# A graph attention layer with residual layer norm on one core: s spread through memory, and the value table written without GpSimd

## The chip, the cores and the metric

One core of one Trainium2 chip runs the whole program as one launch. The metric is the device time of one execution in microseconds (us). TensorE, VectorE, ScalarE and GpSimd are called PE, DVE, ACT and POOL, as in the profile; SP is the engine that only issues DMAs here.

## The reference, cut to what matters

```python
# x: (8192, 128) f32, adj: (8192, 8192) int32 of 0 and 1, W: (128, 128), a: (256, 1)
Wh = x @ W
s, t = Wh @ a[:128, 0], Wh @ a[128:, 0]
e = s[:, None] + t[None, :]
e = where(e > 0, e, 0.2 * e)
e = where(adj > 0, e, -9e15)
h = softmax(e, axis=1) @ Wh
x = x + elu(h)
out = (x - mean(x, -1)) / sqrt(var(x, -1) + 1e-5)
```

## The kernel before, in words

The exponential of a leaky sum falls apart into products. Where s + t > 0 the weight is exp(s) exp(t), elsewhere exp(0.2 s) exp(0.2 t). So the kernel keeps a table V of values for each of 64 chunks of 128 columns: Wh times q1 = exp(t) and Wh times q2 = exp(0.2 t), both scaled, each of the two as a float16 upper half and a float16 remainder (lower half). V[:, c, 0] and V[:, c, 1] are the halves for q1, V[:, c, 2] and V[:, c, 3] those for q2. PE multiplies masks of zeros and ones with these tables. Rows are worked in 16 groups (`NG`) of 512 (`GROUP`), and for each group the 64 chunks come in 16 slabs (`SLABS`) of four chunks (`SC`). A slab of the adjacency matrix is 1 MB.

**The head of the program.** PE turns each x group (`turn_x`, L980), ACT copies it to SBUF (L430), PE projects it with W and the two vectors of a (`project_x`, L992), and DVE and ACT each copy half of the result into `wh` (L638, L439), DVE taking a largest value for each group (L644). The column of s is needed by everybody as a row that stands on all partitions, `s_row`. For that ACT and DVE copy the s column into `s_cols` (L438, L637), PE turns it broadcast over 128 columns (`turn_s`, L1003), four matrices per group, and ACT copies the result (`keep_s`, L444). SP loads the 16 x groups into four buffers, then the first four slabs (L285). These loops are hardware loops.

**Between head and slabs.** DVE and POOL reduce the largest values (L655 to L670, L345). ACT turns two slabs into bytes (`normalize`, L467), then takes the exponentials q1 and q2 (L479, L480), DVE scales them (L672, L673) and stores the path flag (L702). ACT, having read the flag (L280), issues the next slab (`load_next`, L285) and begins the values. PE meanwhile sums all 64 chunks of `wh` for a mean (L1037).

**Row group 0.** In slab m, ACT writes the upper halves for q1 (`high_values`, four activations, L493), compares two chunks of s and t (L501), and normalizes slab m + 2. POOL writes the upper halves for q2, 16 instructions in a row (L352). DVE writes both lower halves (`low_values`, eight instructions, L682, after waits for `high_act` and `high_pool`), ANDs turned mask and comparison (`split`, L731), compares two chunks of the next slab (L718), packs slab m + 2 (L712), and takes the rest (L739). PE at step n turns the packed mask n (L1044) once `neg_ready` says that DVE has ended slab n - 2, then makes the products of slab n - 2 (L1054, L1057).

**Row groups 1 to 15** leave the values out. The accumulators of group g - 1 are read within group g: on ACT by `evacuate` (L520), which stands in its program behind the comparison of slab 3 of group g, and on DVE by `combine` (L747), which stands ahead of its slab 2. PE's first products of group g overwrite an accumulator, so each of the four waits for `mix_ready` from `combine`. The normalization lead of ACT stays at two slabs until slab 21 of the whole program (`up_to`, `NORM_RAMP`), and its order is: comparison of slab n, normalization of slab n + 2.

The order of work on each engine is the program's own. ACT issues the slab loads, each as two DMAs; SP issues x, the first slabs, mask transposes and the last stores.

Of the kernel before, what the change touches and what calls it, by code (L numbers as in the profile page):

```python
# [22 lines left out]
def gat_kernel(nc, x, adj, W, a, out):  # L23
# [13 lines left out]
    TB = 4  # L37
# [17 lines left out]
    with ExitStack() as ctx:  # L55
# [41 lines left out]
        leaky = s_row  # L97
        spare = sb("spare", [P, 1], F32)
# [7 lines left out]
        s_cols = [sb(f"s_cols{k}", [P, RB], F32) for k in range(2)]  # L106
# [53 lines left out]
        psT = [ps(f"psT{k}", [P, GROUP], F32) for k in range(TB)]  # L160
# [38 lines left out]
        p_srow = [psT[2 * k + 1][:, :] for k in range(2)]  # L199
# [19 lines left out]
        s_cols_dve = sem("s_cols_dve")  # L219
        s_cols_act = sem("s_cols_act")  # L220
# [12 lines left out]
        high_pool = sem("high_pool")  # L233
# [57 lines left out]
        def _(sp):  # L291
            def load_x(b, k, first):
                if not first:
                    sp.wait_ge(xt_ready, b * XR + k - XR + 1)
                sp.dma_start(x_nat[k], x_rows[:, bass.ds((b * XR + k) * RB, RB), :]).then_inc(x_landed[k], 16)

            for k in range(XR):
                load_x(0, k, True)
            with sp.Fori(1, NG // XR) as b:
                for k in range(XR):  # L300
                    load_x(b, k, False)

            for n in range(RING):
                load_slab(sp, n)
# [27 lines left out]
        def _(pool):  # L332
# [15 lines left out]
            pool.wait_ge(qs_ready, 2)  # L348

            def high_values(m):  # L350
                cs = slice(m * SC, (m + 1) * SC)
                nc.gpsimd.tensor_tensor(V[:, cs, 2, :], wh[:, cs, 0:C1],  # L352
                                        q2[:, cs].unsqueeze(2).broadcast_to([P, SC, C1]), ALU.mult
                                        ).then_inc(high_pool, 1)

            for m in range(VQ):
                high_values(m)
# [63 lines left out]
        def _(act):  # L421
# [4 lines left out]
            def turn_x(g, k):  # L426
                act.wait_ge(xt_ready, g + 1)
                if not (type(g) is int and g < 2):
                    act.wait_ge(wh_ready, g - 1)
                nc.scalar.copy(x_t[k][:, :], p_xt[k]).then_inc(xt_copied, 1)  # L430

            def keep_wh(g, k):

                act.wait_ge(wh_ready, g + 1)
                if not (type(g) is int and g < 2):
                    act.wait_ge(srow_ready, g - 1)
                half = p_wh[k][1].rearrange("p (c w) -> p c w", w=CW)
                nc.scalar.copy(s_cols[k][:, 2:4], half[:, :, D + 1]).then_inc(s_cols_act, 1)  # L438
                nc.scalar.copy(wh[:, bass.ds(g * RB + 2, 2), :], half).then_inc(wh_act, 1)  # L439

            def keep_s(g, k):

                act.wait_ge(srow_ready, g + 1)
                nc.scalar.copy(s_row[:, bass.ds(g * GROUP, GROUP)], p_srow[k]).then_inc(srow_copied, 1)  # L444

            turn_x(0, 0)
            turn_x(1, 1)
            keep_wh(0, 0)
            for g in range(2, 4):
                turn_x(g, g % 2)  # L450
                keep_wh(g - 1, 1 - g % 2)
                keep_s(g - 2, g % 2)
            with act.Fori(2, NG // 2) as b:
                for k in range(2):
                    turn_x(2 * b + k, k)
                    keep_wh(2 * b + k - 1, 1 - k)
                    keep_s(2 * b + k - 2, k)
            keep_wh(NG - 1, 1)
            keep_s(NG - 2, 0)
            keep_s(NG - 1, 1)  # L460

# [44 lines left out]
            act.wait_ge(srow_copied, NG)  # L506
# [32 lines left out]
            def group(g, first):  # L539

                for m in range(SLABS):
# [63 lines left out]
            with act.Else():  # L605
                act.wait_ge(high_pool, VQ)
                general_group(0)
                with act.Fori(1, NG - 1) as g:
                    general_group(g)
                for r in range(RB):  # L610
                    general_rows((NG - 1) * RB + r)
                load_res(NG - 1)
                last_group(NG - 1)

        @block.vector
        def _(dve):
# [11 lines left out]
            nc.vector.tensor_copy(w_in[:, D:D + 1], p_srow[0][:, 1:2]).then_inc(wt_copied, 1)  # L628
            nc.vector.tensor_copy(w_in[:, D + 1:CW], p_srow[0][:, 0:1]).then_inc(wt_copied, 1)

            def keep_wh(g, k):

                dve.wait_ge(wh_ready, g + 1)
                if not (type(g) is int and g < 2):
                    dve.wait_ge(srow_ready, g - 1)
                half = p_wh[k][0].rearrange("p (c w) -> p c w", w=CW)
                nc.vector.tensor_copy(s_cols[k][:, 0:2], half[:, :, D + 1]).then_inc(s_cols_dve, 1)  # L637
                nc.vector.tensor_copy(wh[:, bass.ds(g * RB, 2), :], half).then_inc(wh_dve, 1)  # L638

            def largest_wh(g):  # L640
# [3 lines left out]
                nc.vector.tensor_reduce(gmax[:, bass.ds(g, 1)], wh[:, bass.ds(g * RB, RB), 0:D], AX.XY, ALU.max,  # L644
                                        apply_absolute_value=True).then_inc(gmax_ready, 1)

            keep_wh(0, 0)
            keep_wh(1, 1)
            largest_wh(0)
            with dve.Fori(1, NG // 2) as b:  # L650
                for k in range(2):
                    keep_wh(2 * b + k, k)
                    largest_wh(2 * b + k - 1)
# [22 lines left out]
            def low_values(m):  # L676

                dve.wait_ge(high_act, m + 1)
                dve.wait_ge(high_pool, m + 1)
                for c in range(m * SC, (m + 1) * SC):  # L680
                    for k, q in ((0, q1), (2, q2)):
                        ins = nc.vector.scalar_tensor_tensor(V[:, c, k + 1, :], wh[:, c, 0:C1], q[:, c:c + 1],  # L682
                                                             V[:, c, k, :], ALU.mult, ALU.subtract)
# [19 lines left out]
            dve.wait_ge(srow_copied, NG)  # L703
# [69 lines left out]
            def group(g, first, last=False):  # L773
                for m in range(SLABS):
# [10 lines left out]
                    elif not last:  # L785
                        compare(g + 1, 0, 0)
# [3 lines left out]
                    if first and m == 0:  # L790
# [162 lines left out]
            with dve.Else():  # L953

                dve.wait_ge(high_pool, VQ)
# [13 lines left out]
        def _(pe):  # L969
# [3 lines left out]
            def turn_x(b, i):  # L973

                g, k = b * XR + i, i % 2
                pe.wait_ge(x_landed[i], 16 * (b + 1))
                if not (type(g) is int and g < 2):
                    pe.wait_ge(xt_copied, g - 1)
                for r in range(RB):
                    ins = nc.tensor.transpose(p_xt[k][:, r * P:(r + 1) * P], x_nat[i][:, r, :], ident[:, :])  # L980
                ins.then_inc(xt_ready, 1)

            def project_x(g, k):
# [196 lines left out]
```

## Time and profile before

| | us |
|---|---|
| median of 3 runs | 1055.78 (1055.59 to 1056.04) |
| profiled execution | 1056.57 |
| its span | 1054.7 |
| PE, DVE, ACT, POOL busy | 1022.3, 822.8, 899.9, 180.8 |

The span is the time from the first to the last instruction of the trace. Busy time of PE is that of its matmuls; a busy PE is not one at its peak.

### The profile page before, as it was taken

What the parts mean: (1) busy time and instruction counts of PE and PEld (TensorE: products, weight loads), DVE (VectorE), ACT (ScalarE), POOL (GpSimd) and SP (SyncE); (2) the same over time, 40 slices, a digit from 0 to 9 for tenths busy, and PEclk for the clock granted to TensorE, in tenths of its full rate; (3) what the DMA queues carried; (4) which work ended last, traced back from release to release, by engine and by line L of the source; (5) the groups of instructions that cost most, each with busy time, mean ns of one, the idle gap of its engine ahead of it and who ended that gap; (6) DMA issues with size and microseconds to landing.
All of it is one profiled execution on the core that took longest, in us unless ns stands there. A gap on an engine that the chain in (4) does not pass through costs nothing.

```text
span 1054.7 us, 32587 instructions
## 1 busy us (share of the span) xinstructions
PE 1022.3 (97%) x13251; PEld 964.4 (91%) x13251; DVE 822.8 (78%) x2284; ACT 899.9 (85%) x1082; POOL 180.8 (17%) x201
## 2 busy tenths in 40 slices
PE   8968899999999999999999999999999999999995
PEld 8968899999999999999999999999999999999995
DVE  4699988777777877777878787787787777787875
ACT  6799799898989898998988889898988899898851
POOL 0230012120212112021211211021121202121121
PEclk9989999999999999999999999999999999999998
DMA  5777689999999999999999999999999999999930
GB/s 150 258 256 235 224 307 363 265 307 299 343 282 289 305 329 302 314 293 315 301 326 314 298 286 293 315 315 302 332 272 307 302 305 316 281 324 296 297 67 13
DMA packets 226148, 297.89 MB, mean 282 GB/s; under 512 B 70224, under 2 KB 94928, under 8 KB 226000
## 3 DMA queue, kind: packets, MB, share of 16 engines
q10 hardware_dynamic: 153872, 272.47, 86.4%
q1 hardware_dynamic: 72128, 23.35, 10.5%
q8 instruction: 105, 1.72, 0.7%
q14 instruction: 43, 0.35, 0.1%
HBM read 276.89 MB, written 4.19 MB: 267 GB/s over the span
## 4 chain that ended last, share of the span: by engine, by line
PE 89%; DVE 8%; issue 1%; ACT 1%; ACTq 0%; DMA 0%; POOL 0%; DVEq 0%; POOLq 0%
PE acc L1057 43%; PE acc L1054 40%; DVE values L682 4%; PE psT L1044 3%; PE acc L992 1%; DVE scratch L739 1%; DVE scratch L731 1%; PE psT L980 1%; DVE packed L712 1%; DVE x_sign L718 1%; PE psT L1003 1%; DMA a_in<-in_L_gnn_a_dram 0%; ACT mask L467 0%; ACTq L285 0%; DVE shared L739 0%
## 5 line engine op out<-in xcount | busy, mean ns | idle before, releaser
L1057 PE MATMUL acc<-values,shared 128*128 128x129 f16 x7680 | 888.7, 221 | 0.0
L1054 PE MATMUL acc<-values,shared 128*128 128x258 f16 x3840 | 887.0, 272 | 0.0
L1057 PEld LDWEIGHTS acc<-values,shared 128*128 128x128 fp8e4 x7680 | 748.7, 97 | 50.4
L467 ACT ACTIVATE mask<-slabs 128x2048 uint8<-128x2048 int32 x256 | 488.9, 1912 | 83.8 <-DVE shared L712 73.8
L1054 PEld LDWEIGHTS acc<-values,shared 128*128 128x128 fp8e4 x3840 | 377.1, 98 | 0.0
L501 ACT ACTIVATE x_sign<-s_row,steep_t 128x512 uint8<-128x512 f32 x512 | 339.1, 712 | 11.8 <-DVE scratch L731 5.7
L718 DVE TENSOR_SCALAR x_sign<-s_row,neg_t 128x512 uint8<-128x512 f32 x512 | 273.7, 576 | 0.0
L731 DVE SCALAR_TENSOR_TENSOR shared<-psT,x_sign 128x256 int32<-128x256 int32 x256 | 96.8, 419 | 167.1 <-PE psT L1044 166.0
L712 DVE SCALAR_TENSOR_TENSOR shared<-mask 128x256 int32<-128x256 int32 x236 | 99.3, 421 | 0.0
L383 POOL TENSOR_TENSOR scratch<-mean_wh,empty 128x512 f32<-128x512 f32 x15 | 15.6, 1042 | 473.7 <-DVE rden L761 473.7
L739 DVE SCALAR_TENSOR_TENSOR shared<-psT,shared 128x256 int32<-128x256 int32 x256 | 95.6, 414 | 0.0
L731 DVE SCALAR_TENSOR_TENSOR shared<-shared,x_sign 128x256 int32<-128x256 int32 x224 | 86.7, 428 | 1.0
L739 DVE SCALAR_TENSOR_TENSOR shared<-shared 128x256 int32<-128x256 int32 x224 | 84.2, 417 | 0.0
L1057 PE MATMUL acc<-values,scratch 128*128 128x129 f16 x512 | 61.7, 226 | 0.0
L1054 PE MATMUL acc<-values,scratch 128*128 128x258 f16 x256 | 61.7, 279 | 0.0
L1057 PEld LDWEIGHTS acc<-values,scratch 128*128 128x128 fp8e4 x512 | 51.2, 100 | 4.0
L1044 PE MATMUL psT<-ident_h,shared 128*128 128x128 f16 x496 | 54.6, 219 | 0.0
L682 DVE SCALAR_TENSOR_TENSOR values<-shared,q,values 128x129 f16<-128x129 f32 x128 | 43.1, 409 | 3.0 <-ACT values L493 3.0
L747 DVE SCALAR_TENSOR_TENSOR scratch<-acc,alpha,scratch 128x129 f32<-128x129 f32 x60 | 20.8, 351 | 28.0 <-ACT rest_part L520 28.0
L389 POOL TENSOR_TENSOR scratch<-scratch,numbers 128x512 f32<-128x512 f32 x15 | 15.6, 1041 | 146.7 <-ACT scratch L528 146.7
L1044 PEld LDWEIGHTS psT<-ident_h,shared 128*128 128x128 f16 x496 | 35.0, 98 | 0.4
L520 ACT ACTIVATE scratch<-acc,beta 128x129 f32<-128x129 f32 x60 | 23.0, 383 | 13.3 <-PE acc L1057 13.3
(104 smaller groups left out, 505.9 us busy)
## 6 DMA issues: line engine op xcount, KB each, us to landing
slabs<-in_adj_dram ACTq DMA_DIRECT2D x504, 512.0 KB, 8.4
x_sign<-in_x_dram SPq DMA_DIRECT2D x16, 256.0 KB, 2.9
slabs<-in_adj_dram SPq DMA_DIRECT2D x8, 512.0 KB, 7.7
scratch<-in_x_dram ACTq DMA_DIRECT2D x16, 256.0 KB, 6.0
out_dram<-scratch ACTq DMA_DIRECT2D x15, 256.0 KB, 9.8
shared<-shared SPq DMA_TRANSPOSE x112, 8.7
out_dram<-scratch SPq DMA_DIRECT2D x4, 64.0 KB, 1.8
w_in<-in_L_gnn_W_dram ACTq DMA_DIRECT2D x1, 64.0 KB, 2.1
```

Of the source, the lines that this page charges most:

```text
L467: nc.scalar.activation(mask[n % MB], slab[n % RING], ACT.Sign).then_inc(mask_ready, 1)
L501: ins = nc.scalar.activation(above[m % IB][:, c * GROUP:(c + 1) * GROUP], s_row[:, g * GROUP:(g + 1) * GROUP], ACT.Relu, bias=steep_t[:, m ...
L520: nc.scalar.activation(part[:, r, :], acc[r][:, k * C1:(k + 1) * C1], ACT.Copy, scale=factor[:, bass.ds(g * RB + r, 1)]).then_inc(part_rea ...
L682: ins = nc.vector.scalar_tensor_tensor(V[:, c, k + 1, :], wh[:, c, 0:C1], q[:, c:c + 1], V[:, c, k, :], ALU.mult, ALU.subtract)
L712: nc.vector.scalar_tensor_tensor(packed[pack_slot(n)], high, 1, low, ALU.logical_shift_left, ALU.bitwise_or).then_inc(pack_ready, 1)
L718: ins = nc.vector.tensor_scalar(above[m % IB][:, c * GROUP:(c + 1) * GROUP], s_row[:, g * GROUP:(g + 1) * GROUP], neg_t[:, c0 + c:c0 + c + ...
L731: nc.vector.scalar_tensor_tensor(sides(pos_words(g, n % PB))[:, q], turned_mask(n), SIDE_BITS[q], sides(above_words[n % IB])[:, q], ALU.bi ...
L739: ins = nc.vector.scalar_tensor_tensor(sides(neg_words(g, n % PB))[:, q], turned_mask(n), SIDE_BITS[q], sides(pos_words(g, n % PB))[:, q], ...
L747: nc.vector.scalar_tensor_tensor(mix[:, r, :], acc[r][:, 0:C1], alpha[:, bass.ds(g * RB + r, 1)], neg_part[:, r, :], ALU.mult, ALU.add).th ...
L1044: ins = nc.tensor.transpose(turned[(pe_turns(n) - 1) % TB][:, c, :], packed[pack_slot(n)].bitcast(F16)[:, c * P:(c + 1) * P], ident_h[:, :])
L1054: mm(acc[r][:, 0:2 * C1], pos[:, at:at + P], values_of[:, 0:2, :], start=start, stop=False, skip_group_check=True)
L1057: ins = mm(acc[r][:, 2 * C1:3 * C1], neg[:, at:at + P], values_of[:, k, :], start=False, stop=stop and k == 3, skip_group_check=True)
```

## The change

The s row is no longer made by PE and ACT for each group. Only group 0 is: `turn_s` runs once. When `wh` is complete, PE turns the 64 s columns at once into a tile of 64 x 128, ACT copies it (`s_lines`), SP stores it to a tensor in memory and, when that has landed, reads groups 1 to 15 of it back with a broadcast over 128 partitions (3.9 MB). DVE waits for it (`srow_landed`) ahead of the first comparison for group 1, ACT at the start of group 1. The loops of the head are unrolled, and SP issues one slab load behind each four x loads. ACT normalizes slab 1 behind the exponentials, not ahead. ACT writes the upper halves for both q1 and q2, eight activations per slab; POOL writes none (`WIDE_Q` is empty). DVE writes all lower halves as before. PE sums 32 of the 64 chunks for the mean ahead of the slabs and four in each of eight steps; the mean is taken at slab 15. The turned masks have three PSUM buffers for four.

```diff
-    TB = 4
+    TB = 3
+        WIDE_Q = range(0)
+        s_lines = sb("s_lines", [NC, P], F32)
+        s_line = nc.dram_tensor("s_line", (NC, P), F32)
...
 # SP
+            for g in range(NG):
+                if g >= XR:
+                    sp.wait_ge(xt_ready, g - XR + 1)
+                sp.dma_start(x_nat[g % XR], x_rows[:, g * RB:(g + 1) * RB, :]).then_inc(x_landed[g % XR], 16)
+                if g % XR == XR - 1:
+                    load_slab(sp, g // XR)
+
+            sp.wait_ge(lines_ready, 1)
+            sp.dma_start(s_line[:, :], s_lines[:, :]).then_inc(lines_stored, 16)
+            sp.wait_ge(lines_stored, 16)
+            rest_of_s = s_line[RB:NC, :].rearrange("c p -> (c p)").unsqueeze(0).broadcast_to([P, N - GROUP])
+            sp.dma_start(s_row[:, GROUP:N], rest_of_s).then_inc(srow_landed, 16)
...
 # POOL
-            for m in range(VQ):
-                high_values(m)
+            with pool.If(path_of(pool) == 1):
+                pool.wait_ge(qs_ready, 2)
+                for m in WIDE_Q:
...
 # ACT, head
-                nc.scalar.copy(s_cols[k][:, 2:4], half[:, :, D + 1]).then_inc(s_cols_act, 1)
...
+            for g in range(2, NG):
+                turn_x(g)
+                if g == 3:
+                    act.wait_ge(srow_ready, 1)
+                    nc.scalar.copy(s_row[:, 0:GROUP], p_srow).then_inc(srow_copied, 1)
+                keep_wh(g - 1)
+            keep_wh(NG - 1)
+            act.wait_ge(lines_turned, 1)
+            nc.scalar.copy(s_lines[:, :], p_lines).then_inc(lines_ready, 1)
...
-            for m in range(AHEAD):
-                normalize(m)
-
+            normalize(0)
             act.wait_ge(bias_ready, 2)
             nc.scalar.activation(q1[:, :], neg_t[:, :], ACT.Exp, bias=stat[:, T_NEG], scale=-1.0).then_inc(q_ready, 1)
             nc.scalar.activation(q2[:, :], neg_t[:, :], ACT.Exp, bias=stat[:, T_NEG_LEAK], scale=-LEAK).then_inc(q_ready, 1)
+            normalize(1)
...
 # ACT, high_values
-                for c in range(m * SC, (m + 1) * SC):
-                    ins = nc.scalar.activation(V[:, c, 0, :], wh[:, c, 0:C1], ACT.Copy, scale=q1[:, c:c + 1])
-                ins.then_inc(high_act, 1)
...
+                    for k, q in ((0, q1), (2, q2)):
+                        for c in range(m * SC, (m + 1) * SC):
+                            ins = nc.scalar.activation(V[:, c, k, :], wh[:, c, 0:C1], ACT.Copy, scale=q[:, c:c + 1])
+                        ins.then_inc(high_act, 1)
...
 # DVE, low_values
-                dve.wait_ge(high_act, m + 1)
-                dve.wait_ge(high_pool, m + 1)
...
+                for k, q in enumerate((q1, q2)):
+                    dve.wait_ge(high_act, 2 * m + k + 1)
...
+                        for c in range(m * SC, (m + 1) * SC):
+                            ins = nc.vector.scalar_tensor_tensor(V[:, c, 2 * k + 1, :], wh[:, c, 0:C1], q[:, c:c + 1],
+                                                                 V[:, c, 2 * k, :], ALU.mult, ALU.subtract)
...
 # PE, head
-                turn_x(0, i)
-                project_x(i - 1, (i - 1) % 2)
-                turn_s(i - 2, i % 2)
...
+            for g in range(2, NG):
+                turn_x(g)
+                project_x(g - 1)
+                if g == 2:
+                    turn_s()
+            project_x(NG - 1)
...
+            nc.tensor.transpose(p_lines, wh[:, :, D + 1], ident[:, :]).then_inc(lines_turned, 1)
+            pe.wait_ge(srow_copied, 1)
+
+            EARLY_SUMS = NC // 2
...
 # PE, step
-                if n == 3:
-                    pe.wait_ge(mean_taken, 1)
+                if n < SLABS and EARLY_SUMS + (n - AHEAD) * SC < NC:
+                    sum_values(range(EARLY_SUMS + (n - AHEAD) * SC, EARLY_SUMS + (n - AHEAD + 1) * SC))
```

## Rows read from the trace of the kernel before

**Rows 1.** Windows: length, each engine's busy us (instructions), granted clock, DMA share, GB/s

```profile
60.00:80.00 20.00, 17.99 (x203) 15.97 (x201) 20.00 (x61) 20.00 (x33) 2.40 (x3) 0.88 0.79 258
200.00:300.00 100.00, 100.00 (x1326) 94.41 (x1324) 79.73 (x217) 88.48 (x96) 21.14 (x22) 1.00 1.08 308
```

**Rows 2.** Chain that ended last, end of the head: start, length, what

```profile
32.20 0.44 PE psT L1003 x4
32.64 0.44 PE psT L980 x4
...
34.41 0.91 PE acc L992 x8
```

**Rows 3.** Timeline, between head and slabs: start, length, engine, line, tiles, count, idle before

```profile
36.74 3.72 ACT L467 ACTIVATE mask<-slabs 128x2048 uint8<-128x2048 int32 x2
...
38.22 0.14 DVE L664 TENSOR_SCALAR stat<-stat 128x1 f32<-128x1 f32 x1
...
40.35 0.34 ACT L479 ACTIVATE q<-neg_t,stat 128x64 f32<-128x64 f32 x1
...
42.32 0.15 DVE L702 CAST narrow<-stat 128x1 int32<-128x1 f32 x1
...
43.44 2.14 ACTq L285 DMA_DIRECT2D slabs<-in_adj_dram  x2
...
45.62 0.78 ACT L493 ACTIVATE values<-shared,q 128x129 f16<-128x129 f32 x2 [4.70 <-issue]
```

**Rows 4.** Timeline of ACT: one slab of row group 0

```profile
104.77 1.29 ACT L493 ACTIVATE values<-shared,q 128x129 f16<-128x129 f32 x4
105.94 1.33 ACT L501 ACTIVATE x_sign<-s_row,steep_t 128x512 uint8<-128x512 f32 x2
...
107.17 1.91 ACT L467 ACTIVATE mask<-slabs 128x2048 uint8<-128x2048 int32 x1
...
108.97 1.29 ACT L493 ACTIVATE values<-shared,q 128x129 f16<-128x129 f32 x4
```

**Rows 5.** Timeline of DVE: lower halves of slabs 0, 2 and 3

```profile
47.03 7.80 DVE L682 SCALAR_TENSOR_TENSOR values<-shared,q,values 128x129 f16<-128x129 f32 x8 [3.04 <-ACT values L493]
...
66.24 2.19 DVE L682 SCALAR_TENSOR_TENSOR values<-shared,q,values 128x129 f16<-128x129 f32 x8
...
70.80 2.19 DVE L682 SCALAR_TENSOR_TENSOR values<-shared,q,values 128x129 f16<-128x129 f32 x8
```

**Rows 6.** Timeline of POOL: the upper halves for q2

```profile
45.25 17.15 POOL L352 TENSOR_TENSOR values<-shared,q 128x516 f16<-128x516 f32 x16 [7.21 <-issue]
```

**Rows 7.** Timelines of ACT, DVE and PE where row group 0 ends

```profile
130.29 0.38 PE L1044 MATMUL psT<-ident_h,packed 128*128 128x128 f16 x4 [0.51 <-DVE scratch L739]
...
133.01 0.37 ACT L520 ACTIVATE scratch<-acc,beta 128x129 f32<-128x129 f32 x1 [3.28 <-PE acc L1057]
133.27 0.36 ACT L520 ACTIVATE rest_part<-acc,alpha 128x129 f32<-128x129 f32 x1
...
134.97 1.11 DVE L747 SCALAR_TENSOR_TENSOR scratch<-acc,alpha,scratch 128x129 f32<-128x129 f32 x4
...
135.46 0.22 PE L1044 MATMUL psT<-ident_h,packed 128*128 128x128 f16 x1 [1.11 <-DVE scratch L747]
```

**Rows 8.** Windows around PE's idle stretch: columns as in rows 1

```profile
52.00:54.00 2.00, 0.16 (x2) 0.00 (x0) 2.00 (x3) 2.00 (x3) 2.00 (x3) 1.00 0.91 298
...
56.00:58.00 2.00, 0.00 (x0) 0.00 (x0) 2.00 (x3) 2.00 (x3) 2.00 (x2) 0.50 0.84 273
...
64.00:65.00 1.00, 1.00 (x11) 0.86 (x10) 1.00 (x4) 1.00 (x3) 0.00 (x0) 0.62 0.52 96
```

**Rows 9.** Timeline of PE: where the slabs begin

```profile
59.20 0.58 PE L1044 MATMUL psT<-ident_h,packed 128*128 128x128 f16 x4 [7.04 <-DVE scratch L739]
```

**Rows 10.** DMA issues of the page: size, us from issue to landing

```profile
x_sign<-in_x_dram SPq DMA_DIRECT2D x16, 256.0 KB, 2.9
slabs<-in_adj_dram SPq DMA_DIRECT2D x8, 512.0 KB, 7.7
```

More of the change, by code:

```diff
@@ L97, in gat_kernel, with prods @@
         leaky = s_row
+        def prods(m):
+            return [v_words[:, (m + 2) * QW + k * SC * C1:(m + 2) * QW + (k + 1) * SC * C1]
+                    .rearrange("p (c w) -> p c w", w=C1) for k in range(2)]
         spare = sb("spare", [P, 1], F32)
@@ L157, in gat_kernel @@
         rstd = sb("rstd", [P, RB], F32)
-        psT = [ps(f"psT{k}", [P, GROUP], F32) for k in range(TB)]
+        psT = [ps(f"psT{k}", [P, GROUP], F32) for k in range(4)]
         turned = [psT[k][:, 0:GROUP // 2].bitcast(F16).rearrange("p (c m) -> p c m", c=SC) for k in range(TB)]
@@ L198, in gat_kernel @@
         p_xt = [psT[2 * k][:, :] for k in range(2)]
-        p_srow = [psT[2 * k + 1][:, :] for k in range(2)]
+        p_srow = psT[1][:, :]
+        p_lines = acc[0][0:NC, 0:P]
         p_mean = psT[3][:, 0:D]
@@ L424, in _, with turn_x, keep_wh @@
                           allow_slow_non_contiguous=True).then_inc(w_in_landed, 16)
-            def turn_x(g, k):
+            def turn_x(g):
                 act.wait_ge(xt_ready, g + 1)
-                if not (type(g) is int and g < 2):
+                if g >= 2:
                     act.wait_ge(wh_ready, g - 1)
-                nc.scalar.copy(x_t[k][:, :], p_xt[k]).then_inc(xt_copied, 1)
-            def keep_wh(g, k):
+                nc.scalar.copy(x_t[g % 2][:, :], p_xt[g % 2]).then_inc(xt_copied, 1)
+            def keep_wh(g):
                 act.wait_ge(wh_ready, g + 1)
-                if not (type(g) is int and g < 2):
-                    act.wait_ge(srow_ready, g - 1)
-                half = p_wh[k][1].rearrange("p (c w) -> p c w", w=CW)
-                nc.scalar.copy(s_cols[k][:, 2:4], half[:, :, D + 1]).then_inc(s_cols_act, 1)
[L439 to L460, printed above, removed]
+                half = p_wh[g % 2][1].rearrange("p (c w) -> p c w", w=CW)
+                nc.scalar.copy(wh[:, g * RB + 2:(g + 1) * RB, :], half).then_inc(wh_act, 1)
+            turn_x(0)
+            turn_x(1)
+            keep_wh(0)
+            for g in range(2, NG):
[7 more added lines that the diff above has]
+            nc.scalar.copy(s_lines[:, :], p_lines).then_inc(lines_ready, 1)
             def normalize(n):
@@ L643, in largest_wh @@
                 dve.wait_ge(wh_act, g + 1)
-                nc.vector.tensor_reduce(gmax[:, bass.ds(g, 1)], wh[:, bass.ds(g * RB, RB), 0:D], AX.XY, ALU.max,
+                nc.vector.tensor_reduce(gmax[:, g:g + 1], wh[:, g * RB:(g + 1) * RB, 0:D], AX.XY, ALU.max,
                                         apply_absolute_value=True).then_inc(gmax_ready, 1)
[L647 to L653, printed above, removed]
+            keep_wh(0)
+            for g in range(1, NG):
+                keep_wh(g)
+                largest_wh(g - 1)
             largest_wh(NG - 1)
@@ L789, in group @@
                     rest(g, n)
-                    if first and m == 0:
+                    if first and m == SLABS - 1:
                         take_mean()
@@ L972, in _, with turn_x @@
             pe.wait_ge(consts_ready, 3)
[L973 to L977, printed above, removed]
+            def turn_x(g):
+                pe.wait_ge(x_landed[g % XR], 16 * (g // XR + 1))
+                if g >= 2:
                     pe.wait_ge(xt_copied, g - 1)
                 for r in range(RB):
-                    ins = nc.tensor.transpose(p_xt[k][:, r * P:(r + 1) * P], x_nat[i][:, r, :], ident[:, :])
+                    ins = nc.tensor.transpose(p_xt[g % 2][:, r * P:(r + 1) * P], x_nat[g % XR][:, r, :], ident[:, :])
@@ L1005, in turn_s @@
                 ins.then_inc(srow_ready, 1)
             nc.tensor.transpose(p_wh[0][0][:, 0:D], w_in[:, 0:D], ident[:, :]).then_inc(wt_ready, 1)
-            turn_x(0, 0)
+            turn_x(0)
             pe.wait_ge(wt_copied, 1)
-            mm(p_srow[0][:, 0:2], w_t[:, :], a_in[:, :], start=True, stop=True).then_inc(wt_ready, 1)
-            turn_x(0, 1)
+            mm(p_srow[:, 0:2], w_t[:, :], a_in[:, :], start=True, stop=True).then_inc(wt_ready, 1)
+            turn_x(1)
             pe.wait_ge(wt_copied, 3)
-            project_x(0, 0)
@@ L1015, in _ @@
-            for i in range(2, XR):
-                turn_x(0, i)
-                project_x(i - 1, (i - 1) % 2)
-                turn_s(i - 2, i % 2)
-            with pe.Fori(1, NG // XR) as b:
-                for i in range(XR):
-                    turn_x(b, i)
-                    project_x(b * XR + i - 1, (i - 1) % 2)
-                    turn_s(b * XR + i - 2, i % 2)
-            project_x(NG - 1, 1)
-            turn_s(NG - 2, 0)
-            turn_s(NG - 1, 1)
+            project_x(0)
@@ L1151, in _ @@
             with pe.Else():
+                sum_values(range(EARLY_SUMS, NC))
                 pe.wait_ge(ones_col, 2)
```

97 lines of the change are left out of this document (46 added, 51 removed).

## The prediction

> **What bounds the kernel now.** I read the windows first. From 200 us on PE is busy in all of its 100 us and no other engine is: 79.7 for DVE, 88.5 for ACT [rows 1]. A change in the first row group is worth exactly what it moves the moment from which PE runs without a gap. Between 60 and 80 us DVE and ACT are both full and PE is not [rows 1], so group 0 is paced by one of these two. The timelines say which. DVE takes 70.80 - 66.24 = 4.56 us per slab [rows 5]; ACT takes 108.97 - 104.77 = 4.20 [rows 4] and so runs ahead. Before slab 2 DVE is far slower: eight lower halves take 7.80 us at slab 0, where they take 2.19 later [rows 5], and POOL's upper halves run from 45.25 to 62.40 [rows 6]. The last view is that of the seam between groups 0 and 1: PE begins its last step of group 0 at 130.29, ACT's `evacuate` waits 3.28 us for PE, and PE begins group 1 at 135.46 after 1.11 us idle [rows 7]. That 135.46 is the mark to compare with; behind it the program is the same.
>
> **The head.** Each x group put a chain of `turn_s` 0.44, `turn_x` 0.44 and `project_x` 0.91 on PE, and the last ended at 34.41 + 0.91 = 35.32 [rows 2]. The turns of s of groups 1 to 13 stood ahead of that end and go: 13 x 0.44 = 5.7 us, so 29.6. The copies of s on ACT and both engines' small copies lay beside PE and are worth nothing of their own. What is late next could be x: an x load takes 2.9 us to land, SP may reissue a buffer after its turn, some 4 x 1.35 - 0.44 = 5.0 us before need, and now three slabs of two 512 KB each stand ahead of some x loads. Eight such DMAs in a row take a median of 7.7 us each to land [rows 10]. A slab of 1.05 MB takes 3.4 us at the 308 GB/s of a full DMA [rows 1]. The bounds: 0 if the slabs hide, and 2 x 3.4 = 6.8 if the second and third are wholly added. A slab and an x load behind it, 3.4 + 2.9 against 5.0, would be 1.3 late, and later groups then have that much more time; part of the slab passes while SP still issues the x load, so I take half, 0.6: the head ends at 30.2. Unrolling and static addresses I cost at nothing; PE's chain hides them.
>
> **Between head and slabs.** Before, ACT began to normalize 1.42 us after the end of the head, did two (3.72), and the exponentials began at 40.35, 5.03 us after it [rows 2, 3]. Now it copies its half of `wh`, waits for one turn on PE and copies `s_lines`: I put 1.5 us for these, the same as the two s copies they replace (below it is the single copy, about 0.8, above it perhaps 2.5). One normalization of 1.86 follows, so the exponentials begin at +3.35, that is 33.55. The biases are no later: L664 ended 3.04 us after the head's end [rows 3]. The second normalization fits behind the exponentials while DVE works 42.47 - 40.35 = 2.1 us on to the flag, and costs 0.15. From the exponentials to the first upper half it was 45.62 - 40.35 = 5.27 us, 2.14 of it two DMA issues [rows 3]; nothing in these issues changes, and I keep them. ACT's first value starts at 33.55 + 5.27 + 0.15 = 39.0, against 45.62: 6.6 us won. SP's broadcast may share the issue path then; bounds -1.5 to +2.
>
> **Row group 0.** POOL's work leaves and with it the slow lower halves. From slab 0 to slab 2 DVE took 66.24 - 47.03 = 19.2 us, and 9.1 at its later pace, so some 10 us are won there if DVE stays the bound [rows 5]. It does not. ACT's slab is four values 105.94 - 104.77 = 1.17, two comparisons 107.17 - 105.94 = 1.23, one normalization 1.80, 4.20 together [rows 4]. Four more values bring it to 5.37, over DVE's 4.56. PE needs 135.46 - 1.11 - 130.29 = 4.06 per step [rows 7] and, in eight steps, 8 more f32 products for the mean, 0.9 by the same count in L992 [rows 2]: 4.96, still hidden under 5.37. So ACT paces the group: 39.0 + 0.3 for the two factors + 16 x 5.37 = 125.2.
>
> The cover that is gone is ACT's lead. Before, it had done its comparisons for slabs 16 to 19 and waited for PE at the seam [rows 7]. Now it comes to group 1 at 125.2 with four comparisons (4 x 0.61 x 2 = 4.9) and three normalizations (5.4) in its program ahead of `evacuate`: 135.5. From the first `evacuate` to both parts are 0.62 us, and from `combine` to PE 135.46 - 134.97 = 0.49 [rows 7]: with a handover, 1.15. PE's first product of group 1 starts at 136.65. Mark to mark that is 1.2 us later than before. The 6.6 us won ahead of the slabs and the 10 won on DVE are eaten.
>
> PE itself could have been there sooner: its last step of group 0 starts once DVE has packed slab 17 and ended slab 15, about 1.3 us behind ACT's last normalization (between 0 and the 2.4 that DVE's slab has beside the lower halves), so at 126.5, and ends at 130.6. From there to 136.65 it is idle, 6.1 us.
>
> **The clock in that gap.** PE stopped soon after 52.0, the granted clock was 1.00 until 54 and 0.50 at 56 to 58 (1.2 GHz) [rows 8]. It resumed at 59.20 after 7.04 us idle [rows 9], and the window 64:65 with its mean of 0.62 puts the return to 2.4 GHz near 64.76 [rows 8]: 5.5 us at half speed, while 1.11 us idle at the seam brought none. A gap of 6.1 us is nearer to 7.04 than to 1.11, and it now stands at the point from which PE is the bound, so the half-speed stretch is paid in full: half of it, 0 to 2.8 us. The early gap cost nothing because DVE was behind it; this one has no cover. I take 2.0, somewhat under 5.5 / 2, as the return may come sooner. The Trainium skill, "TensorE: Matmul & The Clock Gate" (Part 1, What's actually happening), says that the slow clock is the default and that sustained activity releases it; by that, the gap before group 1 would be paid at its end. The trace agrees in rows 8.
>
> **The spread.** 3.9 MB are needed by ACT and DVE only when slab 16 is compared, some 85 us after they are issued at about 35. Group 0 had a DMA share of 0.79 at 60 to 80 [rows 1] and asks less now (5.37 us per MB for 4.56). I cost it at nothing; if that cover is gone, slabs 4 to 6 come late. The slabs have ACT's lead of three normalizations (16 us) in between. Three PSUM buffers for masks cost nothing: PE already waits for the rest of slab n - 2 ahead of turning n, which frees the third one back. The mean moves off PE's way and nobody waits. In the head the wait `srow_copied` of PE has only the early sums behind it.
>
> **Sum.** +1.2 + 2.0 = +3.2 us. The profiled execution of 1056.57 would become 1059.8; it lies 0.8 above the median of 1055.78, so the median becomes 1059.0.
>
> **The rivals.**
> A, *the clock stays up in the gap*, or returns at once. For it: 1.11 us brought no fall, and the grant at 52 to 54 was still full [rows 7, 8]. Against it: 6.1 us is far longer than that. Then +1.2: 1057.0.
> B, *ACT's added halves are cheaper, not slower in the end*. The same 129 elements from PSUM follow each other at 133.27 - 133.01 = 0.26 [rows 7], against 1.17 / 4 = 0.29. If eight in a row kept 0.255, a slab would be 5.05, and 16 of them give 5.1 us: with the clock still falling, 3.2 - 5.1 = -1.9, so 1053.9. It decides on the other side of 1055.78 once a slab takes ACT less than 5.37 - 3.2 / 16 = 5.17. Against it: the value rows themselves never show that pace.
> C, *DMA lateness*. The broadcast, on SP's queue, holds back slab 4 to 6 on ACT's, or the three early slabs hold back x. For it: x comes every 1.35 us now with slabs between, and there are 3.9 MB more in the stretch up to 50. At x's half bound less what is in the sum, 3.4 - 0.6 = 2.8 us more: 1061.8. The Trainium skill, "DMA: Bandwidth & Descriptors" (Queues, rings and completion order), has each DMA engine alternate between its queues packet by packet; no run here shows how large packets of a broadcast share with the slabs' 2 KB rows. By it the slabs would slow but not stop.
> D, *it does what it is said to do*: ACT isn't the bound, the lead suffices and the seam follows DVE. The two terms at the front, 6.6 + 10, then shorten all: 1039. It needs 4.56 or less per slab from an engine that took 4.20 with half of the values; next to excluded.
>
> **From numbers to chances.** Main case 0.50, own range 1057.6 to 1060.6 (clock term 0.5 to 2.8, x 0 to 1.2). A 0.22, B 0.10, C 0.15, D 0.03. About 0.2%, 2.1 us, is what a measurement of this kernel can tell from no change. Slower by more: main but 0.05, C, 0.02 of A, 0.62. Faster by more: half of B and D, 0.08. Within: 0.30. The range 1054.0 to 1062.5 takes in A, B's middle and most of C.
>
> **What would show it.** Right: head's last L992 ends near 30; ACT's first L493 near 39; L682 eight in some 2.2 us or stretched by waits for ACT, never 7.8; slab pace 5.4 in group 0 with ACT full and DVE idle before L682 for ACT L493; L520 near 135.5 with nearly no wait for PE; PE waiting some 6 us for DVE L747 ahead of 136.7, then a granted clock of 0.50 for 2 to 5 us. Wrong: ACT waiting for slabs at L467, a slab pace under 5.17, L520 still waiting for PE, or a first row of group 1 ahead of 134.

## The result, and the profile after

The changed kernel takes 1060.68 us (median of 5 runs, 1060.21 to 1062.18), the kernel before 1056.04 beside it (5 runs). The ratio is 1.0044 with a 95% interval of 1.0033 to 1.0054: 4.6 us slower, forecast 3.2. The profiled execution has a span of 1059.4 (before 1054.7) and a time of 1061.19.

These are windows of the changed kernel, with the columns of [rows 1]. The first and the last are the stretches of that group; the third takes in the seam, the change from row group 0 to row group 1.

```profile
60.00:80.00 20.00, 19.74 (x243) 18.54 (x241) 18.31 (x56) 20.00 (x41) 0.00 (x0) 1.00 0.60 203
100.00:120.00 20.00, 14.71 (x192) 13.36 (x190) 18.30 (x57) 20.00 (x45) 0.00 (x0) 1.00 0.58 187
120.00:140.00 20.00, 11.35 (x140) 10.19 (x138) 14.43 (x41) 20.00 (x32) 0.00 (x0) 0.88 0.81 268
200.00:300.00 100.00, 100.00 (x1326) 94.38 (x1324) 78.19 (x215) 89.76 (x102) 17.98 (x19) 1.00 1.08 295
```

ACT (fourth engine) is full for the whole of group 0, POOL is empty, and DVE has slack. PE is nearly full too between 60 and 80 us (19.74), where products for the mean stand in its steps, but ACT waits for nobody between its first value and `evacuate`. From 200 us on PE is full at a granted clock of 1.00, as before. So the loss lies ahead of that, and it can be read at one mark: PE's first turn of group 1, at 135.46 before [rows 7].

The timeline of the changed kernel: start, length, engine, line, tiles, count, idle before. First its head and what follows, answering [rows 2, 3].

```profile
20.14 0.66 PE L988 MATMUL psT<-ident,x_sign 128*128 128x128 f32 x4 [2.66 <-DMA x_sign<-in_x_dram]
...
26.48 0.66 PE L988 MATMUL psT<-ident,x_sign 128*128 128x128 f32 x4 [0.79 <-DMA x_sign<-in_x_dram]
...
30.96 2.00 PE L998 MATMUL acc<-w_in,x_t 128*128 128x130 f32 x16
...
35.93 0.35 ACT L479 ACTIVATE q<-neg_t,stat 128x64 f32<-128x64 f32 x1
...
39.52 1.28 ACTq L296 DMA_DIRECT2D slabs<-in_adj_dram  x2
...
40.85 0.70 ACT L502 ACTIVATE values<-shared,q 128x129 f16<-128x129 f32 x2 [2.53 <-issue]
...
42.17 2.31 DVE L689 SCALAR_TENSOR_TENSOR values<-shared,q,values 128x129 f16<-128x129 f32 x8 [2.45 <-ACT values L502]
```

The head ends at 32.96 (35.32 before), ACT's values begin at 40.85 (45.62), and DVE's lower halves of slab 0 take 2.31 us (7.80 before [rows 5]). Then one slab of ACT and the seam, answering [rows 4, 7].

```profile
46.53 0.39 ACT L502 ACTIVATE values<-shared,q 128x129 f16<-128x129 f32 x1
...
50.10 1.90 ACT L469 ACTIVATE mask<-slabs 128x2048 uint8<-128x2048 int32 x1
51.90 0.39 ACT L502 ACTIVATE values<-shared,q 128x129 f16<-128x129 f32 x1
...
127.06 0.72 ACT L510 ACTIVATE x_sign<-s_row,steep_t 128x512 uint8<-128x512 f32 x1
...
137.35 0.36 ACT L529 ACTIVATE scratch<-acc,beta 128x129 f32<-128x129 f32 x1
...
138.51 0.27 PE L1044 MATMUL psT<-ident_h,packed 128*128 128x128 f16 x1 [6.01 <-DVE scratch L754]
```

ACT's slab takes 51.90 - 46.53 = 5.37 us. It leaves group 0 at 127.06 and reaches `evacuate` at 137.35; it waits for nobody there. PE waits for the accumulators (for DVE's `combine`, which waits for ACT's `evacuate`) for 6.01 us and begins at 138.51, 3.05 later than before. The windows behind it (columns as above) show the granted clock, answering [rows 8]:

```profile
136.00:138.00 2.00, 0.00 (x0) 0.00 (x0) 0.00 (x0) 2.00 (x6) 0.00 (x0) 0.50 1.03 389
...
141.00:142.00 1.00, 1.00 (x10) 0.87 (x8) 0.11 (x1) 1.00 (x3) 0.00 (x0) 0.50 0.72 270
142.00:143.00 1.00, 1.00 (x15) 0.91 (x13) 1.00 (x4) 1.00 (x2) 0.00 (x0) 0.96 0.19 61
```

PE runs at half speed (1.2 GHz) from 138.51 to about 142.1. From the mark to the end of the span are 1059.4 - 138.51 = 920.89 us, before 1054.7 - 135.46 = 919.24. The whole loss is therefore 3.05 at the mark and 1.65 behind it, 4.7 between the two profiled executions. The DMA rows of the page, answering [rows 10], with the spread:

```profile
x_sign<-in_x_dram SPq DMA_DIRECT2D x16, 256.0 KB, 4.6
slabs<-in_adj_dram SPq DMA_DIRECT2D x8, 512.0 KB, 6.0
s_row<-s_line SPq DMA_DIRECT2D x1, 3840.0 KB, 12.7
```

### The profile page after: what moved, and what is told of

The parts are those of the page before. It is cut to its first block, busy times and chain, and to the rows that moved or that the text cites. A ratio compares the mean times of both kernels' runs of the same rounds, so it can differ in the third digit from the quotient of the medians.

```text
span 1059.4 us, 32233 instructions
## 1 busy us (share of the span) xinstructions
PE 1017.0 (96%) x13192; PEld 959.0 (91%) x13192; DVE 817.3 (77%) x2268; ACT 908.9 (86%) x1116; POOL 163.5 (15%) x185
## 4 chain that ended last, share of the span: by engine, by line
PE 87%; ACT 8%; DMA 2%; issue 1%; ACTq 1%; DVE 1%; SPq 0%; POOL 0%; POOLq 0%
PE acc L1057 43%; PE acc L1054 40%; ACT mask L469 3%; PE psT L1044 3%; ACT values L502 3%; ACT x_sign L510 2%; DMA x_sign<-in_x_dram 1%; ACTq L296 1%; PE acc L998 1%; PE psT L988 1%; DMA a_in<-in_L_gnn_a_dram 0%; ACT scratch L592 0%; ACT scratch L590 0%; DVE scratch L905 0%; SPq L296 0%
## 5 line engine op out<-in xcount | busy, mean ns | idle before, releaser
L469 ACT ACTIVATE mask<-slabs 128x2048 uint8<-128x2048 int32 x256 | 488.9, 1911 | 83.7 <-DVE shared L719 71.9
L502 ACT ACTIVATE values<-shared,q 128x129 f16<-128x129 f32 x128 | 39.2, 400 | 2.5 <-issue 2.5
L689 DVE SCALAR_TENSOR_TENSOR values<-shared,q,values 128x129 f16<-128x129 f32 x128 | 36.6, 348 | 4.1 <-ACT values L502 2.4
## 6 DMA issues: line engine op xcount, KB each, us to landing
s_row<-s_line SPq DMA_DIRECT2D x1, 3840.0 KB, 12.7
```

The costliest lines, as they stand in the source:

```text
L469: nc.scalar.activation(mask[n % MB], slab[n % RING], ACT.Sign).then_inc(mask_ready, 1)
L502: ins = nc.scalar.activation(V[:, c, k, :], wh[:, c, 0:C1], ACT.Copy, scale=q[:, c:c + 1])
L689: ins = nc.vector.scalar_tensor_tensor(V[:, c, 2 * k + 1, :], wh[:, c, 0:C1], q[:, c:c + 1], V[:, c, 2 * k, :], ALU.mult, ALU.subtract)
```

## The experiments

Ten kernels were run, 4 to 11 executions of each, with the kernel before beside them (its medians were 1055.83 to 1056.15, and each ratio is to the median of its own rounds). The first five columns of numbers are of the profiled execution. "Mark" is PE's first turn of group 1, "rest" is span minus mark, which is 919.2 to 919.3 where the clock stayed up at the seam and nothing was lost behind it.

| run | head ends | first value | mark | PE idle before | rest | median | ratio (95%) |
|---|---|---|---|---|---|---|---|
| before | 35.3 | 45.62 | 135.46 | 1.11 | 919.2 | 1056.04 | 1 |
| changed | 33.0 | 40.85 | 138.51 | 6.01 | 920.9 | 1060.68 | 1.0044 (1.0033 to 1.0054) |
| e1 | 33.7 | 41.56 | 133.88 | 1.37 | 919.3 | 1054.08 | 0.9980 (0.9971 to 0.9989) |
| e2 | 34.3 | 44.59 | 142.36 | 6.02 | 921.9 | 1065.90 | 1.0091 (1.0075 to 1.0106) |
| e3 | 33.9 | 41.80 | 139.34 | 0.51 | 919.3 | 1059.87 | 1.0035 (1.0022 to 1.0049) |
| e4 | 34.0 | 41.88 | 135.76 | 2.26 | 924.5 | 1058.05 | 1.0020 (1.0011 to 1.0029) |
| e5 | 29.5 | 37.54 | 135.17 | 6.01 | 920.9 | 1057.88 | 1.0014 (1.0005 to 1.0023) |
| e6 | 31.7 | 39.59 | 127.46 | 3.18 | 920.8 | 1051.51 | 0.9958 (0.9945 to 0.9972) |
| e7 | 30.0 | 37.88 | 126.00 | 3.42 | 921.2 | 1049.17 | 0.9930 (0.9917 to 0.9944) |
| e8 | 28.8 | 36.69 | 123.95 | 2.16 | 921.1 | 1046.94 | 0.9914 (0.9900 to 0.9927) |
| e9 | 29.8 | 37.65 | 125.23 | 2.16 | 921.0 | 1047.64 | 0.9917 (0.9903 to 0.9930) |
| e10 | 28.6 | 36.68 | 123.52 | none | 919.3 | 1043.96 | 0.9884 (0.9869 to 0.9899) |

The head's end is scattered: kernels with the same head ended it between 31.7 and 34.0 (changed, e1, e3, e4, e6), in part by the landing of x. With x loaded first PE waits for no x load behind its first group and still ended between 28.6 and 30.0 (e5, e7 to e10): four turns of x that begin near 8.7 us take 1.06 us in e7 and 0.60 in e8, and no run here shows what decides that. A profiled execution can so lie a microsecond or two off its median; "rest" doesn't have that scatter.

**e1, the new head with the old division of the values.**

```diff
 # POOL
+            pool.wait_ge(qs_ready, 2)
+            for m in range(VQ):
+                ...
+                nc.gpsimd.tensor_tensor(V[:, cs, 2, :], ...).then_inc(high_pool, 1)
...
 # ACT
-                    for k, q in ((0, q1), (2, q2)):
+                    for k, q in ((0, q1),):
...
 # DVE
+                dve.wait_ge(high_pool, m + 1)
...
```

> The changed head (s through memory, unrolled loops, slabs between x loads) with the old division of the values: POOL writes the upper halves for q2, ACT only those for q1. Theory (ACT's pace and the seam cost, the head alone gains): the first upper half on ACT stays near 40.9 us and slab pace goes back to DVE's 4.56 from slab 2 on, with lower halves of slab 0 again near 7.8 us; PE's first turn of group 1 comes near 130.7 (before 135.5, changed 138.5), the gap ahead of it is near 1.1 us, the granted clock stays 1.00, and the time is 4 to 5 us under that of the kernel before, some 1051.5. Rival (the head's own edits, such as the sums of the mean inside the steps or the broadcast, cost time that the head's gain hides): 1054 or more.

Measured: 1.9 us under before, not 4 to 5. The seam and the clock were as the theory has them, but the mark came at 133.88, not 130.7. The head and ACT's first value were 0.7 us later than expected (41.56 for 40.9); what else was late is shown by the timelines of DVE and POOL in e1.

```profile
44.79 8.43 DVE L689 SCALAR_TENSOR_TENSOR values<-shared,q,values 128x129 f16<-128x129 f32 x8 [4.36 <-POOL values L369]
...
64.42 2.18 DVE L689 SCALAR_TENSOR_TENSOR values<-shared,q,values 128x129 f16<-128x129 f32 x8
...
43.63 17.20 POOL L369 TENSOR_TENSOR values<-shared,q 128x516 f16<-128x516 f32 x16 [7.35 <-issue]
```

DVE waited 4.36 us, in the end for POOL's first product, which began only 7.35 us after POOL's last instruction, though its factors had been ready since 37.9. ACT's four values were written at 42.85, so the last 1.9 us of that wait are POOL's alone. Before, the same stretch is there, 7.21 us of "issue" [rows 6], but ACT's values, written at 47.0, came last [rows 5]. I had taken ACT for the engine that holds DVE back in e1 too. So the new head alone is a gain, but POOL's late start caps it.

The time is that of the rival (1054 or more), so its reason has to be looked at as well. DVE reaches slab 2 at 64.42, 1.8 us ahead of before (66.24), the mark is 1.6 ahead, and the rest is 919.3. The missing gain is therefore lost ahead of slab 2 and not by the sums in the later steps or behind the seam.

**e2, the new division of the values in the kernel before.**

```diff
-            for m in range(VQ):
-                high_values(m)          # POOL
...
 # ACT
-                for c in range(m * SC, (m + 1) * SC):
-                    ins = nc.scalar.activation(V[:, c, 0, :], ..., scale=q1[:, c:c + 1])
-                ins.then_inc(high_act, 1)
+                for k, q in ((0, q1), (2, q2)):
+                    for c in range(m * SC, (m + 1) * SC):
+                        ins = nc.scalar.activation(V[:, c, k, :], ..., scale=q[:, c:c + 1])
+                    ins.then_inc(high_act, 1)
...
```

> The kernel before with the division of the values alone changed: ACT writes all upper halves, POOL none. Theory: ACT's first upper half stays at 45.6 us, its slab takes 5.37, evacuate begins at 45.6 + 0.3 + 86 + 10.3 = 142.2, PE's first turn of group 1 at 143.3 (before 135.5), after some 6 us idle and with the granted clock at 0.50 for 2 to 5 us behind it: 7.8 + 1 to 2.7, so some 1065.5. Rival (losing POOL's lock on DVE is worth what it seems, and the added activations hide): at or under 1056.

Measured: 1065.90, 10 us slower, with the mark at 142.36. The timelines of ACT and PE in e2:

```profile
120.46 0.69 ACT L483 ACTIVATE values<-shared,q 128x129 f16<-128x129 f32 x2
...
125.84 0.69 ACT L483 ACTIVATE values<-shared,q 128x129 f16<-128x129 f32 x2
...
141.21 0.36 ACT L510 ACTIVATE scratch<-acc,beta 128x129 f32<-128x129 f32 x1
...
142.36 0.26 PE L1031 MATMUL psT<-ident_h,packed 128*128 128x128 f16 x1 [6.02 <-DVE scratch L735]
```

Again 5.38 us per slab, an unhindered `evacuate`, 6.02 us of idle PE. This division is the loss, and the head of the change hides half of it. DVE's lower halves of slab 0 take 2.32 us here, so the slow ones of before (7.80) go with POOL's work and not with the head. The half speed lasted longer behind the mark than in the changed kernel, to about 148.3 (5.9 us for 3.6), and cost 2.7 (921.9 against 919.2).

**e3, PE kept busy in the gap.** 24 spare products whose result nobody reads.

```diff
+                        if start and taken is not None and turns == SLABS + AHEAD and r == 0:
+                            pe.wait_ge(mean_taken, 1)
+                            for _ in range(24):
+                                mm(p_mean, ones[:, :], ident[:, :], start=True, stop=True)
```

> The changed kernel with 24 spare f32 products on PE (5.5 us, into the bank that held the mean, read by nobody) in its idle stretch ahead of the first product of group 1. Theory (half speed behind the gap costs 1.7 us of the 4.7): PE's first turn of group 1 stays at 138.5, the granted clock stays 1.00 between 134 and 143, and the time falls by 1.6 us, to some 1059.0. Rival (the clock costs nothing of its own, as other engines set the pace there): same time as the changed kernel, 1060.7, or more.

Windows of e3 behind its fill:

```profile
136.00:138.00 2.00, 2.00 (x21) 2.00 (x19) 0.00 (x0) 2.00 (x3) 0.00 (x0) 1.00 0.96 342
138.00:140.00 2.00, 1.49 (x17) 1.28 (x16) 0.76 (x3) 2.00 (x8) 0.00 (x0) 1.00 1.07 342
140.00:142.00 2.00, 2.00 (x30) 1.88 (x28) 1.32 (x5) 2.00 (x3) 0.00 (x0) 1.00 0.98 334
```

The clock stays at its upper level, and "rest" falls from 920.9 to 919.3: 1.6 us, as forecast. The median fell by only 0.8, because this kernel's head ended 1.0 later (mark 139.34); from the medians alone the term would not be settled, from the mark it is. It is the half speed, and nothing else, that is paid behind the seam.

**e4, ACT's `evacuate` of group 0 two slabs earlier.**

```diff
                     if m == 3 and not first:
-                        evacuate(g - 1)
+                        if g > 1:
+                            evacuate(g - 1)
                         load_res(g - 1)
...
+                    if g == 1 and m == 1:
+                        evacuate(0)
```

> The changed kernel with ACT's evacuate of group 0 two slabs earlier: behind the normalization of slab 19 (m = 1), not behind the comparison of slab 19 (m = 3). Later groups are as they were. Theory (the place of evacuate in ACT's program makes ACT's lag bite): evacuate begins at 134.3, not 137.4, DVE's combine at 134.9, PE's first turn of group 1 near 135.4 instead of 138.5, its gap 2.9 us; if the clock then stays up the time falls by 3.1 + 1.7 = 4.8 to 1055.9, if it falls all the same to 1057.6. Rival (comparisons and normalizations left behind evacuate are then late for DVE and PE, and what is won is given back within group 1): 1060 or more.

`evacuate` began at 134.14, the mark came at 135.76 in spite of a head that ended a microsecond later, and the clock stayed up behind it. But the median fell by 2.6 and not 4.8. What was given back shows in PE's waits in e4 behind the seam (engine, line, who was waited for: us, times, longest) and in two windows; the changed kernel has no such wait, and a clock of 1.00, there.

```profile
PE psT L1047 <- DVE scratch L757: 2.0, 1, 2.0
PE psT L1047 <- DVE shared L749: 1.3, 1, 1.3
...
202.00:204.00 2.00, 2.00 (x18) 1.77 (x16) 0.67 (x2) 2.00 (x3) 0.00 (x0) 0.53 1.08 301
204.00:206.00 2.00, 2.00 (x20) 1.74 (x17) 1.76 (x5) 1.47 (x3) 0.00 (x0) 0.62 1.01 340
```

The first wait is the next seam, which PE leaves at 201.43, and behind it the granted clock falls to half for 3.4 us. Waits of 3.3 us and 1.7 for the half speed make 5.0 of the 5.3 us by which the rest of 924.5 exceeds 919.2. ACT's lead was missing at that seam: between 140 and 205 us it never waits for DVE, for which it waits 2.9 us in the changed kernel, where PE starts group 1 later. In this profiled execution ACT also waited 2.2 us for slabs, so part may be the DMA; which of the two it was is not shown. It was the slowest of the 11 runs (1062.2, 4.1 above the median), so the usual run gives back less, by the medians some 1 us if its mark is the same. The rival was half right.

**e5, x loads first, then the four slabs.**

```diff
-                if g % XR == XR - 1:
-                    load_slab(sp, g // XR)
+            for n in range(RING):
+                load_slab(sp, n)
```

> The changed kernel with SP's order of before: all 16 x loads, then the four slabs. Theory (the slab loads between x loads starve PE in the head, 2.7 and 0.8 us of waiting in the changed kernel's trace): PE waits for no x load behind the first, the head's last projection ends near 29.7 and not 33.0 us, ACT's first upper half comes near 37.5, PE's first turn of group 1 near 135.2, the gap ahead of it and the half speed behind it stay. Time 1060.7 - 3.3 = 1057.4. Rival (slabs 0 and 1 then land late for the first normalizations, and the loss moves behind the head): 1059.5 or more, with ACT waiting for slabs at L469.

PE waits for no x load behind the first group, the head ends at 29.5, all later marks move with it, and the gap is again 6.01 us: 2.8 us under the changed kernel, forecast 3.3. ACT waits for no slab at L469. This is also the figure that the prediction's head should have had without its lateness (29.6).

**e6, three comparisons on DVE and one on ACT in group 0.**

```diff
-                for c in range(SC // 2, SC):                      # ACT
+                for c in range(SC // 2 if g else SC - 1, SC):
...
-                for c in range(SC // 2):                          # DVE
+                for c in range(SC // 2 if g else SC - 1):
```

> The changed kernel with three of the four comparisons of a slab on DVE and one on ACT in row group 0. ACT's slab is then 5.37 - 0.61 = 4.76, DVE's 4.56 + 0.40 = 4.96. Theory (ACT's pace sets the end of group 0 and its order the seam): slab pace 4.96, evacuate near 127.6, PE's first turn of group 1 near 128.8 instead of 138.5, gap near 2 us, clock up. That would be 9.7 + 1.7 less; some 4 us may be given back at the next seam, as in the run with the early evacuate, since ACT again has no lead: some 1053, between 1049 and 1055. Rival (ACT is not what paces group 0, but PE or the DMA): 1058 or more.

1051.51, 9.2 us under the changed kernel, and under the kernel before. PE's timeline at the mark:

```profile
127.46 0.24 PE L1044 MATMUL psT<-ident_h,packed 128*128 128x128 f16 x1 [3.18 <-DVE scratch L754]
```

The mark is 11.05 earlier than in the changed kernel, 1.25 of it by the head. One of ACT's comparisons weighs 0.61 us in each of 16 slabs, 9.8 together, and moving it moves the end by just that: ACT was what paced group 0. The 4 us that I feared at the next seam did not come; PE waits nowhere behind 138 us. The clock was a miss: the gap was 3.18 and not 2 us, and it still brought half speed (rest 920.8).

**e7, both: x first and three comparisons.** The diff is that of e5 and e6.

> Both of the two edits before: x loads first, and three comparisons on DVE in group 0. Theory (the two add, as one shortens the head and the other the group): 3.3 us under e6_dve_three, some 1050. Rival (what is won at the front is lost to the slab loads in groups 1 and 2, which take nearly the whole DMA): equal to e6_dve_three.

1049.17, 2.3 under e6 where 3.3 was forecast; the two add, within the scatter of the head (between these two profiles it ended 1.7 earlier, and the mark came 1.5 earlier).

**e8, three comparisons on DVE in group 1 as well.** As e7, with `g > 1` in place of `g` in both conditions.

> As e7_three_x_first, and DVE keeps three comparisons in row group 1 too. ACT's slab in group 1 is 3.03 - 0.61 = 2.4 us, DVE's 2.45 + 0.40 = 2.85, both under PE's 3.89. Theory (ACT's missing lead is what is given back in groups 1 and 2): ACT reaches the first evacuate 2.4 us sooner and has a lead at the second, PE waits nowhere behind the first seam; 2 to 5 us under e7, some 1047. Rival (the give-back comes from slab loads): equal to e7.

1046.94, 2.2 under e7. What it shows of the reason is mixed: e7 had hardly any wait left to lose in group 2 (0.2 us), so the gain is that of the mark, 126.00 to 123.95. Of these 2.05 us 1.2 are the earlier head of this profile (28.8 for 30.0), which leaves some 0.85 to the earlier first `evacuate`. Part of my reason, the lead at the second seam, was not needed. PE and the clock at the seam of e8:

```profile
123.95 0.22 PE L1044 MATMUL psT<-ident_h,packed 128*128 128x128 f16 x1 [2.16 <-DVE scratch L754]
...
124.00:125.00 1.00, 1.00 (x12) 0.94 (x13) 0.58 (x3) 1.00 (x1) 0.00 (x0) 0.80 1.11 350
125.00:126.00 1.00, 1.00 (x9) 0.87 (x8) 0.00 (x0) 1.00 (x3) 0.00 (x0) 0.50 1.05 371
```

The clock fell only when PE had been at work again for some 0.6 us.

**e9 and e10, the order at the seam on top of e8.** e9 is e8 with the edit of e4. e10 is e9 with:

```diff
-                    if m == 2 and not first:
+                    if m == 2 and g > 1:
                         combine(g - 1)
...
                     split(g, n)
+                    if m == 1 and g == 1:
+                        combine(0)
```

> e8_three_two_groups with ACT's evacuate of group 0 two slabs earlier, as in e4_seam_early. Theory (in e8 it is no longer ACT that comes last at the seam: DVE's combine starts at once behind its slab 17, at 123.46, and ACT's first parts are ready at 122.2): nothing is won, within 1 us of e8's 1046.9. Rival (ACT's place is still what holds the seam): 2 to 3 us less.

> e9_seam_act, and DVE's combine of group 0 stands behind its split of slab 17 and not behind all of slab 17. Theory (DVE's order is the last wait at the seam, and half speed follows from it): combine near 121.4, PE's first turn of group 1 near 121.9 and not 123.95, gap under 0.6 us, clock stays 1.00: 2.0 + 1.6 less than e8, some 1043.4. Rival (half speed comes from the gaps within group 0, not from the seam's): only 2.0 less, 1044.9, with the granted clock still at 0.5 to 0.6 behind the seam.

e9 did nothing (1047.64, within the runs of e8): `combine` still came at the end of DVE's slab 17. The timelines of DVE and PE in e10:

```profile
123.04 0.69 DVE L757 SCALAR_TENSOR_TENSOR scratch<-acc,alpha,scratch 128x129 f32<-128x129 f32 x2
...
123.52 0.22 PE L1049 MATMUL psT<-ident_h,packed 128*128 128x128 f16 x1
124.03 0.22 PE L1049 MATMUL psT<-ident_h,packed 128*128 128x128 f16 x1
```

PE's turns follow its last products with no wait, and the windows of e10 keep a granted clock of 1.00:

```profile
122.00:124.00 2.00, 2.00 (x28) 1.76 (x26) 1.83 (x7) 1.80 (x8) 0.00 (x0) 1.00 0.53 204
124.00:126.00 2.00, 2.00 (x30) 1.90 (x29) 1.84 (x6) 2.00 (x4) 0.00 (x0) 1.00 0.48 74
```

The median is 1043.96, 3.0 under e8 (forecast 3.5) and 12 us under the kernel before: ratio 0.9884 (0.9869 to 0.9899). The clock's part is as forecast, 1.8 us (rest 919.3 for e8's 921.1). So the rival falls: gaps of 0.91 us stand in the steps of group 0 here too, and the clock stayed up. The mark's part is not as forecast. It is 0.4 us (123.52 for 123.95) and not 2.0, because PE ended its last step of group 0 only then, 1.7 later than in e8. In this profile ACT waited for a slab, and DVE behind it:

```profile
51.61 1.91 ACT L469 ACTIVATE mask<-slabs 128x2048 uint8<-128x2048 int32 x1 [2.06 <-DMA slabs<-in_adj_dram]
```

That wait is 0.5 us in e8, 0.8 in e9 and none in e5 and e7, all with x loaded first: the slabs have become tight. e10 keeps all of the change and adds the x loads first, three comparisons on DVE in two groups, and the two moves at the seam.

## Why the prediction was right, and where it was off

1. **Which engine.** Right. ACT paced group 0, PE was the bound behind the seam, POOL and DVE had slack. e6 shows it by moving one comparison.
2. **ACT's slab, 5.37 us.** Right: 5.37 in the trace, in all 16 slabs (40.85 to 127.06, with the factors 86.2, forecast 86.2).
3. **The seam, 10.3 us from the end of group 0 to `evacuate` and 1.15 on to PE.** Right: 10.29 and 1.16. PE's idle stretch was 6.01 us for 6.1. e4 shows that the place of `evacuate` in ACT's program is what makes ACT's lag bite, though moving it alone doesn't keep all of the gain.
4. **The clock, 2.0 us.** Right in kind, 1.65 in size (3.6 us at half speed behind the mark, of which half is 1.8); shown by e3. The Trainium skill's rule ("TensorE: Matmul & The Clock Gate", What's actually happening), that the slow clock is the default and activity releases it, agrees: 0.50 granted at 136:138 with PE idle, 1.00 from 143 on, and no fall where e3 kept PE busy. Rival A falls with that.
5. **The head, 30.2.** This term was mis-sized. It ended at 33.0. The taken-out turns of s were worth what I said (e5: 29.5 for 29.6), but PE waited 2.66 and 0.79 us for x and not 0.6. SP's timeline in the changed kernel shows where:

```profile
11.70 1.21 SPq L296 DMA_DIRECT2D slabs<-in_adj_dram  x2
12.95 4.03 SPq L306 DMA_DIRECT2D x_sign<-in_x_dram  x4
17.02 2.74 SPq L296 DMA_DIRECT2D slabs<-in_adj_dram  x2
20.83 4.36 SPq L306 DMA_DIRECT2D x_sign<-in_x_dram  x4
```

The x load issued at 12.95, right behind a slab, took 7.1 us to land, where my sum had 3.4 + 2.9, and PE needed it 4.5 us after its issue, not 5.0: 2.66 late. Later groups did not have more time for it, as I had written. SP may reload that buffer only when PE has turned it, which was now late too, so the load at 20.83 came 0.79 late. The 2.74 us that SP needed for the slab between them held up nothing: SP waited another 1.0 us for PE's turn. The DMA share was 1.03 from 4 to 12 us and 1.05 from 20 to 28 us (before 0.61 and 0.51), so the slabs did not hide beside x. I had taken half of the lateness that my own sum gave (1.3), on no row. A lateness of 3.45 is outside the main case (0 to 1.2) and is the bound of rival C (3.4): the half of C that concerns x came true. Its other half did not; the spread landed in 12.7 us and no slab was late for ACT, as costed.
6. **Between head and values, 8.8 us.** It took 7.9: the exponentials began at +2.97 instead of +3.35, and from them to the first value it took 4.92 instead of 5.42, the two issues being 1.28 us instead of 2.14.
7. **The sum.** At the mark +3.05 for +1.2, behind it +1.65 for +2.0, together 4.7 for 3.2. Items 4 to 6 are the difference: +2.8 - 0.9 - 0.35 = +1.5. That it is no larger is in part luck, as the errors of items 4 and 6 took off almost half of that of item 5. The measured 1060.68 lies just above the main case's own range (1057.6 to 1060.6; its terms as given make 1056.9 to 1060.4) and 1.1 below rival C.

Rival B falls: eight activations never ran at 0.255, they took 2.34 us in the slab above, 0.29 each. (At 0.255 its slab would have been 5.07, not 5.05.) Rival D falls as it stands, but e6 and e10 are what it asked for, an ACT light enough for the gain at the front to arrive.

## What to carry to other kernels

Before work is moved onto an engine, look at how far that engine runs ahead and what stands in its program behind the stage: here ACT's four comparisons and three normalizations, hidden by a lead of a few slabs, became 10 us of path once the lead was gone. A slab pace is set by the sum on the slower of two engines, so 0.61 us of work in the wrong place costs 16 times its length; balance (4.76 and 4.96 us) was worth more than any of the head's savings. An idle stretch of PE ahead of its dense part costs its own length and can cost a half-speed stretch behind it.

## What the runs showed of the hardware that I had not expected

- POOL began its first product 7.2 to 7.4 us after the end of its reduction over partitions, with the operands ready for 3.8 us (before) and 5.8 us (e1). What it does in that time the profile calls only "issue"; it was not tried what causes it.
- The length of an idle stretch alone does not tell whether the granted clock falls. It stayed at 1.00 after 2.26 us idle in e4, and fell after 2.01 at the next seam of the same run, after 2.16 in e8 and e9 and after 3.18 in e6. In e8 PE was back at work before it fell. The half-speed stretch cost 1.65 us in the changed kernel and 2.7 in e2 behind equal gaps of 6.0 us.
- Slab loads between x loads on one issuing engine kept the DMA share at 1.03 from 4 to 12 us (before 0.61), and the x loads landed later, in a median of 4.6 us and not 2.9, 7.1 right behind a slab. With x first (e5) that median is 3.5.
